# Experts on tiles of 128 tokens, and token choice, last MLP and last norm as one stage

**Profiler page.** One profiled execution on the slowest core, in us unless ns is written; L12 is line 12 of the kernel. 1 busy time (PEld: TensorE's weight loads), 2 busy tenths in 40 slices (PEclk: granted clock), 3 DMA queues, 4 the chain that ended last, 5 costly groups with the idle time before them and its releaser, 6 DMA issues. The chain is left out here.

```text
span 5639.6 us, 90563 instructions
## 1 busy us (share of the span) xinstructions
PE 4434.3 (79%) x24346; PEld 1388.1 (25%) x24346; DVE 4020.2 (71%) x4768; ACT 3053.3 (54%) x6232; POOL 1904.1 (34%) x1904
## 2 busy tenths in 40 slices
PE   5865777777777659978489999999999999997538
PEld 1232111111111123336222222222222222222223
DVE  2367999999999615545588888888888888880232
ACT  2366555555555461110077777777777777784204
POOL 0122899999999510020011111111111111111202
PEclk9987666666666778985599999999999999997859
DMA  5356111111111210023422222222222222212403
GB/s 109 88 180 221 37 40 40 39 40 40 40 39 40 75 36 13 20 68 109 122 47 49 48 48 49 48 48 45 43 43 43 46 49 48 48 40 72 129 15 83
DMA packets 214960, 343.15 MB, mean 61 GB/s; under 512 B 78221, under 2 KB 171265, under 8 KB 213762
## 3 DMA queue, kind: packets, MB, share of 16 engines
q1 hardware_dynamic: 153698, 241.18, 18.1%
q0 software_dynamic: 53888, 91.68, 6.1%
q10 hardware_dynamic: 6944, 5.02, 0.3%
HBM read 215.82 MB, written 121.02 MB: 60 GB/s over the span
## 5 line engine op out<-in xcount | busy, mean ns | idle before, releaser
L1955 DVE TENSOR_REDUCE sb_att_pm<-att_ps_m 128x2 f32<-128x784 f32 (+10 forms) x1920 | 1874.4, 1027 | 415.2 <-PE att_ps_m L1914 358.1
L1937 ACT ACTIVATE sb_att_prob<-att_ps_s 128x448 f32<-128x448 f32 (+5 forms) x3744 | 1701.6, 536 | 626.0 <-PE att_ps_s L1885 544.8
L1980 POOL DMA_DIRECT2D mid_att<-sb_att_o x896 | 448.2, 501 | 2175.2 <-ACT sb_att_o L1944 2047.9
L1885 PE MATMUL att_ps_s<-sb_att_qb,sb_att_kb 64*128 64x448 bf16 (+5 forms) x3744 | 928.0, 356 | 134.1 <-issue 55.4
L1900 PE MATMUL att_ps_o<-sb_att_prob,sb_att_vh 128*32 128x448 f32 (+5 forms) x7488 | 1025.7, 545 | 9.1 <-issue 9.1
L914 DVE TENSOR_TENSOR_SCAN sb_scan_h<-scan_ps_dt,sb_scan_last,sb_scan_drive 128x448 f32<-128x448 f32 x896 | 963.7, 1131 | 0.0
L946 POOL TENSOR_TENSOR sb_scan_ch<-sb_scan_h,sb_scan_mid 128x896 f32<-128x896 f32 x448 | 920.9, 2078 | 8.6 <-DVE sb_scan_h L914 8.1
L878 ACT ACTIVATE scan_ps_dt<-scan_ps_dt,sb_scan_a_neg 128x448 f32<-128x448 f32 x896 | 506.7, 604 | 588.9 <-PE scan_ps_dt L852 588.9
L1914 PE MATMUL att_ps_m<-sb_att_kb,sb_att_qb 64*128 64x392 bf16 (+10 forms) x3840 | 622.8, 353 | 146.2 <-DVE sb_att_pm L1955 85.5
L852 PE MATMUL scan_ps_dt<-sb_scan_dtq,sb_scan_sel 96*128 96x448 bf16 x896 | 364.5, 504 | 194.5 <-DVE sb_scan_h L914 193.8
L1885 PEld LDWEIGHTS att_ps_s<-sb_att_qb,sb_att_kb 64*128 64x128 bf16 x3744 | 275.7, 93 | 980.7 <-ACT sb_att_prob L1937 856.0
(11 more groups left out here) (253 smaller groups left out, 4006.3 us busy)
## 6 DMA issues: line engine op xcount, KB each, us to landing
sb_att_qb<-mid_q_rows SPq DMA_DIRECT2D x768, 49.0 KB
sb_scan_mid<-mid_mamba SPq DMA_DIRECT2D x28, 896.0 KB
mid_mamba<-sb_inp_res POOLq DMA_DIRECT2D x28, 672.0 KB, 6.0
mid_dt_parts<-sb_inp_parts POOLq DMA_DIRECT2D x28, 672.0 KB, 6.4
sb_att_kb<-mid_k_rows SPq DMA_DIRECT2D x128, 147.0 KB
mid_att<-sb_att_o POOLq DMA_DIRECT2D x896, 15.8 KB
sb_norm_o<-mid_att SPq DMA_DIRECT2D x84, 168.0 KB
mid_vals<-sb_qk_v SPq DMA_DIRECT2D x4, 3200.0 KB
```

The lines of the kernel that those rows point to most:

```text
L1885: mult = pe.matmul(ps_s[s][:, live:CH], kb2[rows, p, k0:k0 + KT], qb2[rows, p, q0 + live:q0 + CH], start=True, stop=lo >= hi)
L1937: act.activation(prob[:, s, kt % 4, live:CH], ps_s[slot(p, tile, NT, NS)[0]][:, live:CH], ACT.Exp).then_inc(exps.sem, 1)
L1955: dve.tensor_reduce(pm[:, h, t, 2 * k:2 * k + 2], ps_m[s][:, :, 0:w], AX_X, ALU.max).then_inc(max_read.sem, 1)
L1980: pool.dma_start(A["att"][bass.ds(n * 4 + k, 1), :, c * CH:c * CH + CH].rearrange("g r t -> (g r) t"), o4[32 * k:32 * k + HD + 1, bank, :] ...
```

**Timings so far.**

| | us |
|---|---|
| median of 3 runs | 5638.7 (5628.16 to 5639.85) |
| the profiled execution's own time | 5641.57 |
| its span in the trace | 5639.6 |
| TensorE busy | 4434.3 (79%) |
| VectorE busy | 4020.2 (71%) |
| ScalarE busy | 3053.3 (54%) |
| GpSimd busy | 1904.1 (34%) |
| first expert tile to last result stored in `experts` | 2123.5 to about 2470 |
| rounds and closing steps of `pick_tokens` | 5371 to 5462 |
| `mlp` | 5462 to 5592 |
| last `layer_norm` | 5592 to 5640 |

**Task.**

```python
# mixture of experts (HID 256, 8 experts)
H = gelu(xf @ W1 + b1)
probs = softmax(H @ Wg + bg)
assign = argmax(probs)
for e in range(8):
    y = H @ Wd[e] + bd[e]
    out = out + where(assign == e, probs[:, e] * y, 0)
...
# last block: only the 1567 tokens of highest weight of each image pass the MLP
weights = x @ wr + br
_, idx = top_k(weights, 1568)
sel_idx = idx[:, :1567]
h = gelu(x[sel_idx] @ w1 + b1)
y = (h @ w2 + b2) * weights[sel_idx]
h = layernorm(x + (zeros.at[sel_idx].set(y) + x))
```

**Patch.**

`experts`: a tile is 128 tokens, so a group of 1792 tokens is 14 tiles in place of 16. The bias of an expert is no longer a third matmul of each tile (three bf16 parts against ones); the weights of a group are turned once (tiles and experts on partitions), and a matmul of a table of biases with them is added in PSUM where a tile's sums are turned. Tokens are loaded by whole groups into three buffers (before: half groups in four), a group is two stretches of 896 tokens, one from each half of all tokens, and its results are stored once.

`finish` takes the place of `pick_tokens`, `mlp` and the last `layer_norm`. The search settles two bits a round with three counts, in 16 rounds. All tokens are held in SBUF as 14 units of 2 x 448 tokens on 128 partitions; between the rounds TensorE runs both layers of the MLP, ScalarE the activations, and results stay in SBUF. When the choice stands, its weights go to two rows in SBUF, and a loop over the units multiplies, adds the residual, norms and stores.

```diff
 def experts(nc, sems, A):
-    TT, NTT, U = 112, 4, 4
-    NG, NY = T // (U * CH), U * NTT
+    TT, U = 128, 4
+    NG, NY, NS = T // (U * CH), U * CH // TT, 16
...
             for g in range(NG):
-                for p in range(2):
-                    n = 2 * g + p
-                    added.wait_free(sp, n, 4)
...
+                added.wait_free(sp, 2 * g + 1, 6)
+                for s in range(2):
+                    at = s * (T // 2) + g * HALF_G
+                    sp.dma_start(x[C * s:C * s + C, g % 3, :, :].rearrange("c p t -> c (p t)"),
+                                 A["a1"][:, at:at + HALF_G]).then_inc(x_in[g % 3], 16)
...
                 elif step == "expert":
...
                     for i in range(2):
-                        pe.matmul(ps_y[k % 3][0:TT, :], hid[:, g % 2, i, c, tok], wd[:, i, :], start=i == 0, stop=False)
-                    pe.matmul(ps_y[k % 3][0:TT, :], ones[:], bd3[:], start=False, stop=True).then_inc(y_mm.sem, 1)
+                        mm = pe.matmul(ps_y[k % 3][:], hid[:, g % 2, i, tok], wd[:, i, :], start=i == 0, stop=i == 1)
+                    mm.then_inc(y_mm.sem, 1)
+                elif step == "weights":
+                    weights.wait(pe, g)
+                    pe.matmul(ps_lt[:, 0:TT], wt[:, g % 2, :, :].rearrange("p n e -> p (n e)"), ident[:], start=True,
+                              stop=True).then_inc(weight_mm.sem, 1)
                 elif step == "out":
...
+                    for j, t in enumerate(blocks[n]):
+                        cols = slice(TT * j, TT * j + TT)
+                        pe.matmul(ps_t[:, cols], o[:, g % 2, t, :, :].rearrange("p s c -> p (s c)"), ident[:],
+                                  start=True, stop=False)
+                        mm = pe.matmul(ps_t[:, cols], bd[:, t, :], wt_t[:, g % 2, :], start=False, stop=True)
                     mm.then_inc(o_mm.sem, 1)
...
+def finish(nc, sems, A):
...
         @block.tensor
...
+            def first_layer(u):
+                pe.wait_ge(x_in[u], 32)
+                for i in range(2):
+                    gelus.wait_free(pe, 2 * u + i, 2)
+                    for s in range(2):
+                        half = slice(C * s, C * s + C)
+                        mm = pe.matmul(ps[:, 2 * i + s, 0:CH], w1[half, 128 * i:128 * i + 128], x[half, u, :],
+                                       start=True, stop=True)
+                    mm.then_inc(hid_mm.sem, 1)
+
+            def second_layer(u):
+                gelus.wait(pe, 2 * u + 1)
+                y_done.wait_free(pe, u, 2)
+                for i in range(2):
+                    for s in range(2):
+                        mm = pe.matmul(ps[C * s:C * s + C, OUT[u % 2], 0:CH], w2[:, i, :], hid[:, u % 2, i, s, :],
+                                       start=i == 0, stop=i == 1, tile_position=(0, C * s))
+                mm.then_inc(y_mm.sem, 1)
+
+            for r in range(ROUNDS):
+                pe.wait_ge(counted, 3 * r + 3)
+                pe.matmul(ps[:, COUNT, 0:3], group[:], count[:], start=True, stop=True).then_inc(summed, 1)
+                if r == 1:
+                    pe.wait_ge(w_in, NW)
+                if 1 <= r <= NU:
+                    first_layer(r - 1)
+                if 2 <= r <= NU + 1:
+                    second_layer(r - 2)
...
+            for u in range(NU + 2):
+                if u < NU:
+                    gys.wait_free(pe, u, 2)
+                    pe.matmul(ps[:, GATE[u % 2], 0:CH], spread[:], gates[:, u * CH:u * CH + CH], start=True,
+                              stop=True).then_inc(gate_mm.sem, 1)
+                if 1 <= u <= NU:
+                    v = u - 1
+                    t4s.wait(pe, v)
+                    z_done.wait_free(pe, v, 3)
+                    pe.matmul(ps[:, CEN[v % 3], 0:CH], center[:], t4[:, v % RW, :], start=True,
+                              stop=True).then_inc(cen_mm.sem, 1)
+                if u >= 2:
+                    v = u - 2
+                    squares.wait(pe, v)
+                    lns.wait_free(pe, v, 2)
+                    pe.matmul(ps[:, VAR[v % 2], 0:CH], mean[:], sq[:, v % RW, :], start=True,
+                              stop=True).then_inc(var_mm.sem, 1)
...
         @block.vector
...
+            for r in range(ROUNDS):
+                after(dve.tensor_tensor(cand[:], key[:].broadcast_to([128, 3]), bits[:], ALU.bitwise_or))
+                edge_of(cand[:], 3)
+                for i in range(3):
+                    dve.tensor_scalar(hit[:, i, :], w[:], edge[:, i:i + 1].bitcast(F32), 0.0, ALU.is_ge, ALU.add,
+                                      accum_out=count[:, i:i + 1]).then_inc(counted, 1)
+                after(dve.tensor_scalar(bits[:], bits[:], 2, None, ALU.logical_shift_right))
+                dve.wait_ge(summed, r + 1)
+                after(dve.tensor_scalar(enough[:], ps[:, COUNT, 0:3], float(N_SEL), None, ALU.is_ge))
+                dve.copy_predicated(key[:], enough[:, 0:1], cand[:, 0:1]).then_inc(steps, 1)
+                done[0] += 1
+                after(dve.copy_predicated(cand[:, 1:2], enough[:, 2:3], cand[:, 2:3]))
+                after(dve.copy_predicated(key[:], enough[:, 1:2], cand[:, 1:2]))
...
     run(layer_norm, "ln5", "t3", "a3", router=True)
-    run(pick_tokens)
-    run(mlp, "mlp1", "a3", "t4", ("ffn_w1", "ffn_b1", "ffn_w2", "ffn_b2"),
-        ACT.Gelu_apprx_tanh, "gelu_apprx_tanh_and_others", gate="ws")
-    run(layer_norm, "ln6", "t4", "out")
+    run(finish)
```

More of the change, by code:

```diff
@@ L1157, in _ @@
                 pool.wait_ge(out[i], 32 * len(range(i, NU, 4)))
[L1160 to L1288, removed]
@@ L1320, in experts @@
         y_mm, y_read, reduced = (m.done(n, 16) for n in ("y_mm", "y_read", "reduced"))
+        weight_mm, turned = m.done("weight_mm", 4), m.done("turned", 4)
         o_mm, added = m.done("o_mm", 4), m.done("added", 4)
@@ L1335, in order @@
                     yield "expert", g, n
-                    if g and n == 2:
+                    if g and n == 3:
+                        yield "out", g - 1, 0
+                    if g and n == 5:
+                        yield "add", g - 1, 0
                         yield "out", g - 1, 1
-                    if g and n == 4:
+                    if g and n == 7:
                         yield "add", g - 1, 1
-                    if n == 10:
-                        yield "out", g, 0
-                    if n == 12:
-                        yield "add", g, 0
                     if g + 1 < NG:
-                        if n in (1, 3, 5, 7):
-                            yield "first", g + 1, n // 2
-                        if n == 9:
+                        if n in (2, 4, 6, 8):
+                            yield "first", g + 1, n // 2 - 1
+                        if n == 10:
                             yield "logits", g + 1, 0
-                        if n == 11:
+                        if n == 12:
                             yield "turn", g + 1, 0
+                    if n == 2:
+                        yield "weights", g, 0
             yield "sum", NG, 0
-            yield "out", NG - 1, 1
-            yield "add", NG - 1, 1
+            for n in range(2):
+                yield "out", NG - 1, n
+                yield "add", NG - 1, n
         @block.sync
@@ L1399, in _ @@
                     for i in range(2):
-                        for c in range(U):
-                            mm = pe.matmul(ps_l[32 * c:32 * c + 32, 0:CH], wg[:, i, :], hid[:, g % 2, i, c, :],
-                                           start=i == 0, stop=i == 1, tile_position=(0, 32 * c))
+                        for c, strip in enumerate(strips):
+                            mm = pe.matmul(ps_l[32 * c:32 * c + 32, 0:strip.stop - strip.start], wg[:, i, :],
+                                           hid[:, g % 2, i, strip], start=i == 0, stop=i == 1,
+                                           tile_position=(0, 32 * c))
                     mm.then_inc(logit_mm.sem, 1)
@@ L1406, in _ @@
                     shifted.wait_free(pe, g, 1)
-                    for t in range(NTT):
-                        mm = pe.matmul(ps_lt[0:TT, 128 * t:128 * t + 128], lg[:, TT * t:TT * t + TT], ident[:],
+                    turned.wait_free(pe, g, 1)
+                    for t in range(4):
+                        mm = pe.matmul(ps_lt[:, 128 * t:128 * t + 128], lg[:, TT * t:TT * t + TT], ident[:],
                                        start=True, stop=True)
@@ L1428, in _ @@
         def _(act):
-            for d in (gelus, biased, exps):
+            for d in (gelus, biased, exps, turned):
                 d.start(act)
@@ L1442, in _ @@
                     turn_mm.wait_free(act, g, 1)
-                    act.activation(lg[:], ps_l[:, 0:CH], ACT.Identity, bias=bg[:]).then_inc(biased.sem, 1)
+                    act.wait_ge(filled, 1)
+                    act.activation(lg[:, 0:256], ps_l[:, 0:256], ACT.Identity, bias=bg[:])
```

(146 more changed lines are left out.)

178 lines of the change are left out of this document (72 added, 106 removed).

**Outcome.** The edit saved 4.6% of the run time.

The changed kernel takes 5377.99 us (median of 4 runs, 5373.53 to 5381.87), the kernel before beside it 5639.27 us. The ratio is 0.9539, with a 95% interval of 0.9524 to 0.9554: 261 us less.

What follows compares the result with a forecast made beforehand. It took the matmul engine to pace the experts, and choice, MLP and norm to run one after another in the tail. 5639 - 60 (experts) - 130 (tail) gave about 5450 us, 8 times in 10 between 5415 and 5495.

Steps and rivals of the forecast that it cites:

- A group of experts falls from 48.4 to about 40 us: Experts: 14 full tiles without bias matmul replace 16, and the token wait goes; seven groups and a shorter start give 60 us.
- a quicker start without the bias chain: Start of the experts: shorter without the bias chain, counted within the about 60 us gain, with no size of its own.
- TensorE sets the experts' pace: Experts: the matmul engine sets the pace, working 44.57 of 48.4 us in one group, the vector engine only 27.57.
- The wait for tokens, about 4 us a group: Experts: the wait of about 4 us a group goes, because three whole groups fit into the buffers.
- about 145 us: Tail of choice, MLP and norm: falls from about 275 us to about 145 us, a gain of about 130.
- The step that failed is the round: Search in the tail: a round with three counts and MLP matmuls takes about 4.4 us, 70 us in all for sixteen.
- The MLP disappears inside the search: Tail: MLP on 128 rows, four pairs of matmuls a round, 3.7 us, runs between two counts of the search.
- The strongest way to the other side: Tail and experts: clock stays 0.50, queued counts stretch rounds to 8 us, experts lose time; near 5645 us; slower 0.02.

**Why the prediction was right or wrong.**

The forecast was 5450 us with a range of 5415 to 5495, faster with a chance of 0.97. The direction and the main mechanisms were right; the time, 5378 us, lies below the range. Of 261 us gained, 190 were foreseen. By the traces the missing part is 33 us in attention, which the forecast put at nothing, 23 us in the experts (83 us gained, 60 foreseen) and 16 us in the last block (146 us gained, 130 foreseen).

**The main cause of the outcome.** Two parts that add up. The last stage alone, put into the kernel before, gained 2.6% (ratio 0.974); the experts alone gained 2.0% (0.980), 29 us of it in attention; and the sum is the whole gain (0.9539). By the traces the last block fell by 146 us, from three stages of 272 us to one of 126 us in which the search and the MLP work at the same time. The experts fell by 83 us, by fewer tiles without a bias matmul and by the wait for tokens that went. Another 33 us fell in attention, whose code nobody touched.

**"A group of experts falls from 48.4 to about 40 us": wrong by its own sum.** The terms stood there: 16 tiles with bias, 36 us, become 14 tiles without, 26.6 us; 2 us come back for biases and weights; 4 us of waiting go. 48.4 - 36 + 26.6 + 2 - 4 is 37.0 us, and the seven groups took 36.6 us each. The forecast wrote 40 and so 60 us for the stage where 83 us were measured. That 37.0 lies so near is in part luck. A tile without bias took 1.81 us and not 1.9, which is 1.3 us less a group; the wait for tokens was worth 5.2 us a group (36.2 us over seven) and not 4; and a new wait for VectorE's sums, about 2.1 us a group, stood in no term. The term for a quicker start without the bias chain came to nothing: 32 us from first load to first tile before, 30 us after, and 2 us more at the end.

**TensorE sets the experts' pace: right.** In the kernel before, the experts stage fell by 50 us when only the bias matmul was left out, and by 37 us when only the tokens got six buffers. VectorE did not take over in either.

**"The wait for tokens, about 4 us a group": mis-sized.** The wait is 3.8 us, but it comes in five of the seven groups, and each costs about 7 us, since TensorE's granted clock stands at 0.50 (1.2 GHz) for 5 to 10 us behind it. The Trainium skill, "TensorE: Matmul & The Clock Gate", section "HAM oscillation — how this bites in real kernels", describes this: a wait for data long enough to take the clock down makes the work behind it start cold. The trace agrees: 3.75 us for a tile behind the wait in place of 1.97 us.

**The last block, "about 145 us": right in kind, 126 us in size.** Its terms (70 us of rounds, 20 us of start and closing steps, 50 us for the last part) add up to 140 us, not 145. The step that failed is the round. The forecast guessed 4.2 us for the search alone, had it cover the MLP's 3.7 us of matmuls, and so put a round at 4.4 us. It is the other way round: with the MLP moved behind the search a round took 3.2 us, and with it inside 3.7 us, set by TensorE, whose MLP matmuls alone take 3.4 us of it. The 16 rounds took 57 us in place of 70; the old search took 81 us for 32 rounds. Start and closing steps took 13 us (5245.8 to 5249.8 and 5307 to 5316). What the last part took, 56 us to the end, was nearly foreseen; it began with about 20 us at a low clock, behind a wait of 5 us for the weights of the tokens. The granted clock in that loop after the change is the third number from the end of each line (start:end, length, busy time of each engine):

```profile
5316.00:5320.00 4.00, 4.00 (x5) 1.50 (x6) 1.98 (x4) 0.00 (x0) 0.00 (x0) 0.50 0.00 0
...
5328.00:5332.00 4.00, 4.00 (x6) 1.45 (x6) 1.15 (x2) 1.34 (x3) 1.08 (x2) 0.50 0.26 57
...
5336.00:5340.00 4.00, 4.00 (x10) 1.52 (x10) 1.80 (x4) 2.96 (x5) 1.04 (x2) 1.00 0.13 29
```

**"The MLP disappears inside the search": nearly right.** By itself the MLP on 128 partitions takes 49 us (130 us before, on 64); moving it out of the search cost 30 us by the ratios and 33 us by the traces. Inside, it stretches the search by 8.7 us, because a count waits in TensorE's queue behind the MLP's matmuls. So of the 146 us, about 33 come from working at the same time; the other 113 come from fewer rounds and from an MLP on all partitions with results kept in SBUF (these two were not run apart).

**The strongest way to the other side, a clock that stays at 0.50 and counts that queue: came in small part.** In the rounds the clock stood at 0.50 only at the start, some 10 us; over their whole stretch it was 0.90. In the loop with the norm it stood at 0.50 for the first 20 us and was 0.80 over the whole. Counts did queue behind the MLP's matmuls, but a round became 3.7 us long and not 8.

**Not foreseen at all: 33 us in attention.** The forecast had no term for a stage whose code stays the same. Attention took 2410 to 2420 us in the four profiled kernels that kept its loop at the old place, and 2384 to 2388 us in the four that did not. Adding 116 instructions that do nothing ahead of it, in the kernel before, gained 0.55% (ratio 0.9945, 0.9927 to 0.9964); adding as many as were taken out elsewhere, so that the loop kept its place, left attention at 2420 us. The experts have 140 TensorE instructions less, by the count of the built programs, and so moved the loop. The cause is shown to be the place of the loop in TensorE's instruction stream. In all eight kernels TensorE stands still for 3.8 to 5.4 us at each of the 13 jumps back to the loop's head. In the four with the loop at the old place it stands still a second time, for 2.0 to 2.5 us, about 3 us later, and in the other four it does not. That these stops are fetches of instructions is read from the Trainium skill, not measured. "Runtime: NRT & Kernel Launch", section "Instruction fetch mechanics", of the Trainium skill says that a jump to code that is not at hand must fetch it before going on, and that code comes in blocks of 256 instructions. The traces agree as far as they go: a stop stands at each jump. How far the head may move before the second stop comes back was not tried.

**What to carry to other kernels.**

Price a wait of TensorE by what comes behind it as well: look at the granted clock after the wait, not only at the waiting time. A search in short dependent steps leaves TensorE and ScalarE free, and work of another kind can be put between its steps. A piece longer than the gap stretches the step, and can still pay: here 3.4 us of matmuls in a gap of 2.6 us made a round 0.5 us longer and saved about 30 us in all. Add up the terms of a forecast once more before writing down the result. When code ahead of a long unrolled loop changes, look at the loop's time per pass too: here it gained 1.2% by its place alone (2417 to 2387 us), and a trial with idle instructions ahead of it tells.

**What the runs showed of the hardware that was not expected.**

- 116 TensorE instructions that do nothing, ahead of attention's loop of 13 repeated passes, made the kernel 31 us faster (5643.6 to 5612.2 us). They took away a second stop behind each jump back of 2.0 to 2.5 us, with about 1 us more behind it. A pass took 145.7 us with it in the kernel before, and 143.2 us without it in the kernel after.
- A wait of TensorE of 3.8 us was followed by 5 to 10 us at a granted clock of 0.50, so it cost about 7 us. The six waits of 2.35 to 2.85 us in the experts of the kernel after did not all do the same. Behind three of them the clock stayed at 1.00 (first two lines), and behind the other three it stood at 0.50 for about 3 us (last line, behind a wait of 2.35 us that ended at 2164.98 us). So the length of the wait alone did not decide it:

```profile
2201.80:2204.20 2.40, 0.06 (x2) 0.04 (x1) 2.21 (x3) 0.00 (x0) 0.00 (x0) 1.00 0.00 0
2204.20:2208.00 3.80, 3.80 (x20) 2.28 (x20) 0.47 (x1) 0.00 (x0) 0.00 (x0) 1.00 0.00 0
...
2165.00:2167.00 2.00, 2.00 (x9) 2.00 (x10) 0.00 (x0) 0.00 (x0) 0.00 (x0) 0.50 0.02 4
```

- In the loop with the norm TensorE, shown busy all the time, stayed at a granted clock of 0.50 for 20 us in the kernel after, and for 30 us in the kernel with the last stage alone, whose loop is the same.
